# Low parts of the output weights by negated copies and accumulating DMAs, and two score products summed on GpSimd

### What does this kernel compute?

```python
q = (x @ WQ_w + WQ_b).reshape(4, 1024, 16, 64)
k = (x @ WK_w + WK_b).reshape(4, 1024, 16, 64)
ak, av = ax @ WK_w + WK_b, ax @ WV_w + WV_b          # per batch
k_shift = three copies of k, shifted by -1, 0, +1, zero padded
K = concatenate([ak, k_shift]);  V = concatenate([av, k_shift])
alphas = softmax(einsum('blhd,blhjd->blhj', q, K) / 8)
att = einsum('blhj,blhjd->blhd', alphas, V).reshape(4, 1024, 1024)
return x + att @ WO_w + WO_b                          # x is 4 x 1024 x 512, float32
```

### Which lines change?

GpSimd's subtractions for the output weights go. ScalarE writes, after each high part, the same number negated into the low part's buffer, and two DMAs issued by GpSimd, of four blocks each, add the raw weights from memory to it. ScalarE's copies for the output weights are spread over the blocks of the second half by WO_STEPS instead of two and then one for each block. GpSimd adds the score products of blocks 3 and 4 of the second half, and TensorE collects the sum, once; this collection and that of the first three blocks' sum now stand behind the queries of block 6 instead of ahead of them.

```diff
-POOL_LOW = [i for i in SPLIT if i not in DVE_LOW]
+POOL_LOW = [i for i in SPLIT if i not in DVE_LOW and i[0] != "o"]
+WO_TILES = NC // 2
+WO_STEPS = (1, 3, 2, 2, 0, 0, 0, 0)
...
+POOL_SCORES = (3, 4)
+SECOND_COLLECTS = 1 + NC - SECOND_SUMMED - 1
...
         def low_done(item):
+            if item[0] == "o":
+                return wo_low[item[1] // WO_TILES], 16
...
-                    if before[0] == "v":
+                    if before[0] == "o":
+                        sp.wait_ge(wo_minus_high, before[1] + 1)
+                    elif before[0] == "v":
...
+                elif (h, c) == (1, POOL_SCORES[-1]):
+                    pe.wait_ge(pool_scores_ready, 1)
+                    src = score_slot(1, POOL_SCORES[0])
...
-                if c == 6:
-                    for cc in range(SECOND_SUMMED - 1, 5):
-                        collect_scores(1, cc)
                 if c == 2:
                     spread_weights(0)
                 queries_of(1, c)
+                if c == 6:
+                    collect_scores(1, SECOND_SUMMED - 1)
+                    collect_scores(1, POOL_SCORES[-1])
...
+            def minus_high(c):
+                act.activation(w_lo["o"][:, c, :], raw_slot(("o", c)), ACT.Copy, scale=-1.0).then_inc(wo_minus_high, 1)
...
-                for item in islice(ahead, 2 if c == 0 else 1):
+                for item in islice(ahead, WO_STEPS[c]):
                     weight_high(item)
+                    minus_high(item[1])
...
+            def wo_lows(n):
+                tiles = slice(n * WO_TILES, (n + 1) * WO_TILES)
+                pool.wait_ge(wo_minus_high, tiles.stop)
+                pool.dma_start(w_lo["o"][:, tiles, :], wts["o"][tiles].rearrange("c p n -> p c n"),
+                               accum_op=ALU.add).then_inc(wo_low[n], 16)
+
+            def add_scores():
+                pool.wait_ge(score_term_ready, SEQ[1, 4] + 1)
+                own, other = (score_slot(1, c)[:, 0:TAPS] for c in POOL_SCORES)
+                pool.tensor_tensor(own, own, other, ALU.add).then_inc(pool_scores_ready, 1)
...
-            for c in range(3):
-                weight_low(next(lows))
             for h, c in POOL_SUMS:
                 pair_taps(h, c)
                 add_value(h, c)
-                for item in lows:
-                    weight_low(item)
-                    break
+                if (h, c) in ((0, 0), (0, 1)):
+                    wo_lows(c)
+                if (h, c) == (0, 3):
+                    add_scores()
```

More of the change, by code:

```diff
@@ L92 @@
 SECOND_SUMMED = 3
-SECOND_COLLECTS = 1 + NC - SECOND_SUMMED
+POOL_SCORES = (3, 4)
+SECOND_COLLECTS = 1 + NC - SECOND_SUMMED - 1
 SECOND_SLOTS = (0, 1, 2, 3, 1, 2, 0, 3)
@@ L200, in build @@
         w_low_pool = sem("w_low_pool")
+        wo_minus_high = sem("wo_minus_high")
+        wo_low = [sem(f"wo_low{n}") for n in range(NC // WO_TILES)]
+        pool_scores_ready = sem("pool_scores_ready")
         x_hi_ready = sem("x_hi_ready")
@@ L826, in _ @@
             lows = iter(POOL_LOW)
-            for _ in range(len(POOL_LOW) - NC):
-                weight_low(next(lows))
+            for item in lows:
+                weight_low(item)
             second_x_low()
```

### Where does the old version spend its time?

One profiled execution on the slowest core, in us unless ns is written; L12 is line 12 of the kernel. 1 busy time (PEld: TensorE's weight loads), 2 busy tenths in 40 slices (PEclk: granted clock), 3 DMA queues, 4 the chain that ended last, 5 costly groups with the idle time before them and its releaser, 6 DMA issues.

```text
span 85.1 us, 1573 instructions; the slowest of 8 cores (84.0 to 85.1 us)
## 1 busy us (share of the span) xinstructions
PE 79.6 (94%) x578; PEld 71.5 (84%) x578; DVE 65.9 (78%) x97; ACT 38.3 (45%) x93; POOL 58.8 (69%) x64
## 2 busy tenths in 40 slices
PE   5986899999999999999999999999999999999940
PEld 4764799999999997999999996995878888888830
DVE  2063526586559886995999899999997999999980
ACT  6332489744968080799153463342320223322200
POOL 0000099999999999719999999998960689983000
PEclk9999999999999999999999999999999999999999
DMA  2869999999889885599993200000006991000084
GB/s 32 244 154 292 309 323 279 236 242 261 253 270 368 230 238 163 132 166 227 265 293 96 74 0 0 0 0 8 4 0 82 190 201 20 0 0 0 0 324 170
DMA packets 7447, 13.07 MB, mean 154 GB/s; under 512 B 912, under 2 KB 1296, under 8 KB 7440
## 3 DMA queue, kind: packets, MB, share of 16 engines
q1 hardware_dynamic: 6912, 11.93, 49.6%
q0 software_dynamic: 528, 1.05, 7.5%
HBM read 11.93 MB, written 1.05 MB: 153 GB/s over the span
## 4 chain that ended last, share of the span: by engine, by line
PE 65%; DVE 18%; DMA 8%; issue 3%; SPq 1%; ACT 1%; DVEq 0%
PE ps_k L342 27%; PE ps_q L342 27%; DMA x_raw<-in_xT 8%; DVE value_terms_apart L651 6%; DVE wk_lo L663 6%; PE ps_o L403 4%; DVE raw L698 2%; DVE value L658 2%; PE ps_o L438 2%; PE ps_o L442 2%; PE ps_o L439 2%; DVE x_raw L651 1%; PE ps_s L416 1%; SPq L299 1%; PE ps_s L414 1%
## 5 line engine op out<-in xcount | busy, mean ns | idle before, releaser
L776 POOL TENSOR_TENSOR wk_lo<-raw,wk_hi 128x512 fp32r<-128x512 f32 x7 | 9.1, 1297 | 10.0 <-ACT wk_hi L507 10.0
L651 DVE SCALAR_TENSOR_TENSOR value_terms_apart<-keys,key_to_value,ps_s 128x768 f32<-128x768 f32 x12 | 11.9, 1002 | 0.5 <-PE ps_s L416 0.5
L808 POOL TENSOR_TENSOR pair_value<-value_terms_apart 128x256 f32<-128x256 f32 x11 | 9.0, 821 | 3.5 <-DVE value_terms_apart L651 3.5
L342 PE MATMUL ps_q<-x_hi,wq_hi 128*128 128x256 f32 x64 | 10.8, 287 | 0.6 <-ACT wq_hi L507 0.6
L531 ACT ACTIVATE keys<-ps_k,neg_cond_key 128x257 f32<-128x257 f32 (+1 forms) x16 | 7.6, 476 | 7.9 <-PE ps_k L342 7.9
L632 DVE SCALAR_TENSOR_TENSOR score_terms_apart<-ps_q,biases,keys 128x768 f32<-128x768 f32 x8 | 8.1, 1013 | 3.7 <-PE ps_q L342 2.5
L342 PE MATMUL ps_k<-x_hi,wk_hi 128*128 128x258 f32 (+1 forms) x64 | 10.7, 286 | 0.3 <-ACT x_hi L514 0.3
L342 PE MATMUL ps_k<-x_hi,wk_lo 128*128 128x258 f32 (+1 forms) x64 | 10.6, 285 | 0.2 <-DVE wk_lo L603 0.2
L342 PE MATMUL ps_k<-x_lo,wk_hi 128*128 128x258 f32 (+1 forms) x64 | 10.7, 285 | 0.0
L342 PE MATMUL ps_q<-x_hi,wq_lo 128*128 128x256 f32 x64 | 10.5, 284 | 0.0
L342 PE MATMUL ps_q<-x_lo,wq_hi 128*128 128x256 f32 x64 | 10.4, 281 | 0.0
(11 more groups left out here) (104 smaller groups left out, 167.9 us busy)
## 6 DMA issues: line engine op xcount, KB each, us to landing
raw<-in_wk SPq DMA_DIRECT2D x8, 256.0 KB, 5.6
raw<-in_wq SPq DMA_DIRECT2D x8, 256.0 KB, 6.4
raw<-in_wv SPq DMA_DIRECT2D x8, 256.0 KB, 5.3
raw<-in_wo SPq DMA_DIRECT2D x8, 256.0 KB, 4.3
x_raw<-in_xT SPq DMA_DIRECT2D x4, 264.0 KB, 6.8
raw<-in_x SPq DMA_DIRECT2D x4, 256.0 KB, 3.9
raw<-in_bo POOLq DMA_DIRECT2D x1, 1024.0 KB, 9.3
out<-raw SPq DMA_DIRECT2D x3, 256.0 KB, 2.4
```

The lines of the kernel that those rows point to most:

```text
L342: mm = pe.matmul(dst, stat[a](k), mov[b](k), start=(a, b, k) == (0, 0, 0), stop=(a, b, k) == last)
L651: dve.scalar_tensor_tensor(value_term[n % V_SLOTS], window(c, h), key_to_value[:, c:c + 1], alpha, ALU.add, ALU.mult).then_inc(value_term_ ...
L776: pool.tensor_tensor(w_lo[w][:, c, :], raw_slot(item), w_hi[w][:, c, :].bitcast(F32), ALU.subtract).then_inc(w_low_pool, 1)
L808: pool.tensor_tensor(pair_value[:, n % PAIRS, :], own[:, 0, :], own[:, 1, :], ALU.add).then_inc(pair_ready, 1)
```

### How fast was the old version?

| what | value |
|---|---|
| time, median of 3 runs | 86.77 us (86.68 to 86.93) |
| the profiled execution | 86.84 us, span 85.1 us on its slowest core |
| TensorE (PE) busy | 79.6 us, 94% |
| VectorE (DVE) busy | 65.9 us, 78% |
| GpSimd (POOL) busy | 58.8 us, 69% |
| ScalarE (ACT) busy | 38.3 us, 45% |
| granted TensorE clock | 0.995 to 1.000 |

### Faster or slower?

New time over old: 1.0062, so slower.

The changed kernel took 87.25 us (median; the kernel before 86.77 us), a ratio of 1.0062 with a 95% interval of 1.0038 to 1.0087; by that ratio it is 0.54 us slower. The profiled execution took 87.20 us, with a span of 85.4 us.

A forecast was written before the change was run, and what follows sets the result against it. TensorE's unbroken chain of matmuls was taken to bound the kernel. Saving a collection (-0.4 us) and waiting for GpSimd's sum (+0.7) gave +0.2 to +0.3 us: 87.0 us, range 86.3 to 87.7.

The forecast's parts named there:

- TensorE's matmuls bound the kernel, and one collection saved is worth 0.41 us: Second half's scores: TensorE's gapless matmuls bound the kernel; saving one of six collections lets the next keys begin 0.41 us earlier.
- GpSimd's eight subtractions, 10.3 us, are off the path and buy nothing by themselves: Output weights' low parts: removing 10.3 us of subtractions from GpSimd, an engine not on the chain, saves nothing alone.
- The path to the sum: ScalarE's eighth negated copy, GpSimd's second DMA issue, values and sum end at 54.6; TensorE, there at 53.9, idles.
- +0.2 to +0.3 us: Whole kernel: net change claimed, from -0.4 for the saved collection and +0.7 for TensorE's wait for the sum.
- What is late at 55 stays late: After the merged collection: remaining collections, softmax and the weights' spreading follow in TensorE's order, carrying on the lateness at 55.
- Keys leave ScalarE late, but VectorE has some of it to spare: Keys of blocks 2 to 4: up to 3 us late from ScalarE, partly absorbed by VectorE, which reads them.
- If GpSimd arrives in time, the whole collection is saved, 86.4 us: Merged collection, strongest way to a faster result: GpSimd arrives before 53.9, giving 86.4 us; chance of faster 0.30.
- On the slow side, the second DMA could hold the outputs of block 4: Second accumulating DMA: taking over 9.3 us from 49.4, it would hold block 4's outputs at about 60 us.

### Why was the prediction right on the whole, and which of its terms were off?

The change made the kernel 0.62% slower (1.0038 to 1.0087), 87.25 us for 86.77; forecast were 87.0 us, a range of 86.3 to 87.7, and slower as the likeliest outcome, at 0.45.

The main cause is TensorE's wait for GpSimd's sum of two score products. In the changed kernel GpSimd ends the sum at 54.19; TensorE has been through with its collection before that one, and stands idle for 0.52 us. Against the same kernel with the sum left out (and the product of block 3 missing from the scores), the keys behind that collection began 0.72 us later, and the whole stage was 0.93 us longer (31.03 and 30.10, from the second collection of the first half to the second spreading of the weights). The collection that the sum saves was worth 0.38 us of that stage, so the balance is a loss of 0.55 us. With everything as in the changed kernel, but the sum on GpSimd one place earlier, the ratio to the kernel before fell from 1.0073 to 1.0005; with the merged collection put behind the next keys it was 0.9985; with the low parts' half of the change alone, and no sum, 0.9984.

- **"TensorE's matmuls bound the kernel, and one collection saved is worth 0.41 us."** Right. With the sum left out and one collection fewer, that stage was 0.38 us shorter than before.
- **"GpSimd's eight subtractions, 10.3 us, are off the path and buy nothing by themselves."** Right: the low parts' half alone gave 0.9984 (0.9959 to 1.0010). They matter once the sum stands on GpSimd: with the sum but the old subtractions the kernel lost 1.54%.
- **The path to the sum.** The mechanism was right, the size a little pessimistic. Forecast: eighth negated copy done near 48.0, 1.42 us for the issue of the DMA, 3.3 for two blocks' values, 1.9 for the sum, end at 54.6. Measured: copy done at 47.53, 0.30 until the issue began, then 1.30, 3.1 and 2.0, end at 54.19.
- **"+0.2 to +0.3 us."** About half of what was measured; this is the term that was mis-sized. "What is late at 55 stays late" took the lateness as it was at the keys of block 7, and it grew. By the chains of the two traces those keys began at 54.78 for 54.69, and with the 0.12 us by which the changed kernel's trace was ahead in the first half, 0.21 us late. Then they took 1.61 us for 1.43: the first keys or queries behind a group of collections take about 0.18 us more (in the kernel before the queries of block 6 did, 1.62 us), and that group had moved from ahead of the queries of block 6 to ahead of these keys, a term that the sum left out when it set the end of the collection against the keys' old start. The last three collections took 1.28 us for 1.12, since TensorE's weight loads now waited 0.34 us (0.17 before) for VectorE's product of block 7. 0.21 + 0.18 + 0.16 = 0.55 us, which is the measured loss.
- **"Keys leave ScalarE late, but VectorE has some of it to spare."** Right for TensorE: ScalarE came to the keys of block 2 at 42.14 (39.66 before), VectorE was idle 0.56 us for them, and with these copies but without the sum the stage was 0.05 us longer than before. On the way to the sum nothing was to spare: GpSimd in turn was idle 0.58 us for VectorE and came to the second DMA at 47.58, level with the eighth copy.
- **"If GpSimd arrives in time, the whole collection is saved, 86.4 us."** Not borne out in either of two orders in which TensorE did not wait for the sum, and each lost the collection in its own way. With the sum one place earlier the ratio was 1.0005 (0.9980 to 1.0029), which excludes a gain of 0.4%. There the last collection waited 0.38 us for VectorE's product of block 7. The sum holds GpSimd, and by the traces VectorE too: the low part of block 2, which ran under it, took 1.36 us, and 0.80 in the kernel without the sum. With the merged collection put behind the next keys the ratio was 0.9985 (0.9952 to 1.0017), an interval that just reaches that gain, but the stage was only 0.04 us shorter than before. Here VectorE held up nothing: TensorE had split its collections into two groups, which took 0.57 + 0.46 us where one group of two took 0.89, and the queries behind the second group took 1.63 us for 1.42. These are 0.35 of the collection's 0.38 us.
- **"On the slow side, the second DMA could hold the outputs of block 4."** It did not: the two DMAs took 11.9 us to land (median of the two), longer than the 9.3 us of the bias rows in the kernel before, and no wait of TensorE names them.

That VectorE's low part and GpSimd stand in each other's way is what the Trainium skill states in "SBUF — State Buffer", section "Who interferes with whom": a VectorE instruction with two SBUF inputs contends with a GpSimd instruction that reads SBUF. The traces agree: with the sum one place earlier it ended at 53.46, the low part that began under it at 52.37 ended at 53.73, 0.27 us behind it, and VectorE's products with one input from PSUM took 1.00 to 1.03 us with or without the sum. Nor is it the sum alone that does this. The low parts of blocks 2, 3 and 4 took 2.81 us together in the kernel before, beside the subtractions, 1.75 without sum and subtractions, and 2.66 in the changed kernel: the sum took back most of what the subtractions had left to VectorE.

The 1.3 to 1.4 us of GpSimd for each issue could not be handed to another engine's queue: by the Trainium skill, "DMA: Bandwidth & Descriptors", section "SWDGE vs HWDGE vs iDMA", an accumulating DMA is issued from GpSimd only. The traces show the cost on GpSimd (1.42 and 1.30 us); no run here tried another engine.

What stays open: between the changed kernel timed again and the one with the sum one place earlier the medians differ by 0.69 us (88.16, 87.47), but the stages of the profiled executions by 0.33 us. These two executions themselves took 87.70 and 87.39, 0.31 us apart, as the stages have it. Why most other executions of the changed kernel took longer than its profiled one, the traces cannot say.

### What carries over to other kernels?

Handing a sum to an engine off the path costs time if the engine on the path comes for the result first. Follow the helper's own queue (waits, DMA issues and its ordinary work) up to that instant, and if it is late, move the sum earlier or its reader later before anything else. Then look at what the move does. Here a saved matmul group of 0.4 us was lost to a wait that put the next keys 0.7 us back. The sum put earlier took the gain out of the next engine's slack, and its reader put later took it out of TensorE, by splitting one group of small matmuls in two. When such a group moves or splits, carry its after-effect on the next product along in the sum, and carry a lateness on to the next place where two engines meet.

### What did the runs show of the hardware that was not expected?

- In the second half, the twelve matmuls of keys or queries right behind a group of collections took 1.61 to 1.63 us where others took 1.42 to 1.46 (1.51 behind the spreading of the weights), whichever of them the group stood ahead of. Two groups of one collection each paid this twice.
- VectorE's low part of an attended value (256 columns) took 0.47 us in the kernel without the sum (block 3), and 1.36 us under a GpSimd addition of 768 columns (block 2).
- A GpSimd addition of 768 columns took 1.82 to 2.02 us, and one of 256 columns mostly 0.72 to 0.74; issuing an accumulating DMA of 1 MB took 1.28 to 1.43 us of GpSimd.
- The accumulating DMAs that add the weights took 10.1 to 11.9 us to land (median of two, by kernel), the one that adds the bias rows 8.8 to 10.1 us in the same kernels. The former overlap each other and other loads, so the traces don't tell what made the difference.
